# Row maxima as minima of negated, scaled scores, two last DVE results through PSUM, and an incidence matrix turned by DMA

## The diff under test

The mask is added to the scores, and the sum multiplied by minus the scale in the same DVE instruction, whose minimum over the row is then the bias of the exponential; the separate DVE instruction that made the bias, its semaphore and its wait go. The exponential of one head waits for its own minimum only. The last sum's first half, and the reciprocal ahead of the degree product, are written to the PSUM bank and read from there; the bank of the last product is released one instruction later. The incidence matrix is turned by four DMA transposes a batch on SyncE's queue, instead of 16 PE transposes and four ACT copies. The three sets of order strings are replaced by one set, used for all parts.

```diff
 ORDER = {
     "FA": {                 # all three kinds of part now hold the strings of the new "FAB"
...
     "FAB": {
-        "sp": ("JJJJXTXTTTTTTTTTTTTTTTOOBOO"),
-        "pool": ("KWKKKGFWFBWWBBWBBFWBWWFOOFOO"),
-        "act": ("VVVEEQHEEVQJHQJJEEHEEJFEFGEFHHFFEQEZHQFEEQHFFFBZZZFBBEEHFEEBBBBHBFBEEBHEFBFFBEHEEFHF"
-                "FFFEEHEEHFFBFFBEFEBHFFEFEBHBBBFOFOFOFFO"),
-        "dve": ("VMMVIMMIVQMMLVIQMMQMKIBMKFIKLFBFBMBMBKBFBLIMBMQBFIMQMFQFFFFFFNLIMMFIBMBMFBMBBBIMLIMF"
-                "BBBMBFFFFFIFFFMNMBLBBBBIBMMIBBBMLMFFMMFIFIBNFBFFLFFFFFFFFFFNBFBBFBBBBBFF"),
-        "pe": ("VVSVSQSVQJSQJBSJKKJKSFFBPFFBKBFQPSZQQSFPPFSFFZZZFBBSFPSBBBBBSFPPSFFFPBBBPSBFPFFFSPFF"
-                "FSFBPFBFPFFBBFFFFBBPPBPFBBFBFF"),
+        "sp": ("JJJJXXTTFFFFTTTTTTTTTTTTTTOOBOO"),
+        "pool": ("KWKKKFWGFBWWBBBWBFWBWWFOOFOO"),
+        "act": ("VVEVEHVEEQEQJHQJEEEJHJEEHGHEFEQHEQZEQHFEFEFFBZZZFBBHEFEBEBHBBEBHBFBFEBFEBFEHEFHFFFFE"
+                "EHFEEFFBFHBBEFEFEFFHEHBBBBFOFFOFOFO"),
+        "dve": ("VMVMMVMMMVLQQMMQMMKFBKFBLFKBMMKBBBBBMLMBQMMFQQFFFFFFFFNMMLFBBMMFMBMBBBLFBBBMFFFBFFFF"
+                "FBMBMNMBLBBBBBBMMMFFLFMFMBBNFFMFFLFFFFFFFFFBNBBFBBFBBBFF"),
+        "pe": ("VVSVSVSQJQSQJSBKJKSJBKKBBPQSZQQSPFPPFSFFFZZZFBBSFBBSBBBPFSFFFPSBBPPBBPSFFPFFPSFFFFSB"
+                "BPFFFFBPBFFFFBBPPBPFBBFBFF"),
...
+            def ht(b, t):                                       # SyncE
+
+                sp.wait_ge(hmat_done, b.nth(1, 1))
+                sp.sem_inc(sp_went, 1)
+                if b.before().exists():
+                    sp.wait_ge(ready["x1"], b.before().nth(4, 4))
+                    sp.sem_inc(sp_went, 1)
+                sp.dma_start_transpose(htm[:, :, t * P:(t + 1) * P], hmat[:, t, :]).then_inc(hturned, 16)
...
-                act.activation(escale[:, b.slot], mcol8[:], ACT.Copy, scale=DIM_HEAD ** -0.5).then_inc(mask_done, 1)
+                act.activation(escale[:, b.slot], mcol8[:], ACT.Copy, scale=-DIM_HEAD ** -0.5).then_inc(mask_done, 1)
...
-            def ht(b, t):
-                act.wait_ge(ready["ht"], b.nth(4, t + 1))
-                act.activation(htm[:, t, :], bank_of(b, "ht", t).bitcast(F16)[:, 0:NODES], ACT.Copy)\
-                    .then_inc(by_act["ht"], 1)
...
-                act.wait_ge(nbias_done, b.nth(PAIR_TILES, k + 1))
+                act.wait_ge(by_dve["max"], b.nth(2 * PAIR_TILES, g + 1))
...
-                act.activation(rows[:, slot, e, :], rows[:, slot, e, :], ACT.Exp, bias=nbias[:, slot, e:e + 1],
-                               scale=escale[:, b.slot, t:t + 1],
+                act.activation(rows[:, slot, e, :], rows[:, slot, e, :], ACT.Exp, bias=lowest[:, slot, e:e + 1],
+                               scale=-1.0,
...
-                dve.tensor_tensor_reduce(rows[:, slot, e, :], psS[b.nth(2 * PAIR_TILES, g) % 3][:], mbias[:, b.slot], 1.0, -3.4e38,
-                                         ALU.add, ALU.max, smax[:, slot, e:e + 1]).then_inc(by_dve["max"], 1)
-
-            def bias(b, k):
-
-                t, slot = k % NT, b.nth(PAIR_TILES, k) % ROW_SLOTS
-                dve.wait_ge(by_dve["max"], b.nth(2 * PAIR_TILES, 2 * k + 2))
-                dve.tensor_scalar(nbias[:, slot], smax[:, slot], escale[:, b.slot, t:t + 1], -1.0, ALU.mult,
-                                  ALU.mult).then_inc(nbias_done, 1)
+                dve.tensor_tensor_reduce(rows[:, slot, e, :], psS[b.nth(2 * PAIR_TILES, g) % 3][:], mbias[:, b.slot],
+                                         escale[:, b.slot, k % NT:k % NT + 1], 3.4e38,
+                                         ALU.add, ALU.min, lowest[:, slot, e:e + 1]).then_inc(by_dve["max"], 1)
...
-                dve.reciprocal(rden[:, s], bank_of(b, "o2", t)[:, D:D + 1]).then_inc(rden_done, 1)
+                dve.reciprocal(bank_of(b, "o2", t)[:, D + 1:D + 2], bank_of(b, "o2", t)[:, D:D + 1]).then_inc(rden_done, 1)
...
-                dve.tensor_tensor(rden[:, s], rden[:, s], deg[:, b.index % 3, s], ALU.mult).then_inc(rden_done, 1)
+                dve.tensor_tensor(rden[:, s], bank_of(b, "o2", t)[:, D + 1:D + 2], deg[:, b.index % 3, s], ALU.mult)\
+                    .then_inc(rden_done, 1)
...
-                dve.scalar_tensor_tensor(hb[:, t, :], bank_of(b, "agg", t)[:, 0:D], rdeg[:, b.index % 3, t:t + 1],
+                dve.scalar_tensor_tensor(bank_of(b, "agg", t)[:, 0:D], bank_of(b, "agg", t)[:, 0:D], rdeg[:, b.index % 3, t:t + 1],
                                          hb[:, t, :], ALU.mult, ALU.add).then_inc(by_dve["agg"], 1)
...
-                dve.scalar_tensor_tensor(hb[:, t, :], hb[:, t, :], 0.0, xb[:, t, :], ALU.max, ALU.add)\
+                dve.scalar_tensor_tensor(hb[:, t, :], bank_of(b, "agg", t)[:, 0:D], 0.0, xb[:, t, :], ALU.max, ALU.add)\
                     .then_inc(sum_done, 1)
...
-            def ht(b, t):
-                pe.wait_ge(hmat_done, b.nth(1, 1))
-                out_ = claim(b, "F", "ht", t).bitcast(F16)
-                for i in range(NT):
-                    last = pe.transpose(out_[:, i * P:(i + 1) * P], hmat[:, i, t * P:(t + 1) * P], ident16[:])
-                last.then_inc(ready["ht"], 1)
-
             def dn(b):
-                pe.wait_ge(by_act["ht"], b.nth(4, 4))
+                pe.wait_ge(hturned, b.nth(64, 64))
```

More of the change, by code:

```diff
@@ L87 @@
     "M": ("A", tiles("max", 2 * PAIR_TILES)),
-    "I": ("A", tiles("bias", PAIR_TILES)),
     "E": ("A", tiles("exp", 2 * PAIR_TILES)),
@@ L139 @@
     },
 }
-BANK_USES = {"ht", "dn", "m", "u", "w1", "gt", "z", "m2", "x1", "h1t", "qk", "v",
+BANK_USES = {"dn", "m", "u", "w1", "gt", "z", "m2", "x1", "h1t", "qk", "v",
              "zv", "gz", "wo", "at", "sb", "h2t", "y", "o2", "h3t", "zp", "agg"}
@@ L199, in gnn_kernel @@
         ident = sb("ident", [P, P])
-        ident16 = sb("ident16", [P, P], F16)
         ones = sb("ones", [P, P])
@@ L254, in gnn_kernel @@
         rows = sb("rows", [P, ROW_SLOTS, 2, NODES])
-        smax = sb("smax", [P, ROW_SLOTS, 2])
-        nbias = sb("nbias", [P, ROW_SLOTS, 2])
+        lowest = sb("lowest", [P, ROW_SLOTS, 2])
         pieces = sb("pieces", [P, PIECE_SLOTS, 2, 2, NODES], F16)
@@ L308, in gnn_kernel @@
         ready = {n: sem(f"{n}_ready") for n in sorted(PRODUCTS)}
-        by_act = {n: sem(f"{n}_act") for n in ("ht", "m", "u", "gt", "z", "m2", "h1t", "qk", "v",
+        by_act = {n: sem(f"{n}_act") for n in ("m", "u", "gt", "z", "m2", "h1t", "qk", "v",
                                               "zv", "at", "gexp", "sb", "h2t", "y", "h3t", "zp")}
@@ L318, in gnn_kernel @@
         binv_done = sem("binv_done")
+        hturned = sem("hturned")
         dn_step = sem("dn_step")
@@ L332, in gnn_kernel @@
         shared_done = sem("shared_done")
-        nbias_done = sem("nbias_done")
         exp_done = sem("exp_done")
@@ L347, in gnn_kernel @@
         sum_done = sem("sum_done")
-        freed = {"ht": (by_act, 4), "dn": (by_dve, 1), "m": (by_dve, 4), "u": (by_dve, 2),
+        freed = {"dn": (by_dve, 1), "m": (by_dve, 4), "u": (by_dve, 2),
                  "w1": (by_dve, 4), "gt": (by_act, 4), "z": (by_dve, 4), "m2": (by_dve, 4),
@@ L354, in gnn_kernel @@
                  "y": (by_dve, 4), "o2": (by_dve, 4), "h3t": (by_dve, 2), "zp": (by_act, 4),
-                 "agg": (by_dve, 4)}
+                 "agg": ({"agg": sum_done}, 4)}
         def use_number(name, where):
@@ L488, in store @@
                 sp.dma_start(out[b.index].rearrange("(t p) d -> p t d", p=P), hb[:]).then_inc(out_stored, 16)
-            walk("sp", {("F", "load_adj"): load_adj, ("F", "load_x"): load_x, ("A", "turn"): turn, ("A", "orow"): oturn,
+            walk("sp", {("F", "load_adj"): load_adj, ("F", "load_x"): load_x, ("F", "ht"): ht, ("A", "turn"): turn, ("A", "orow"): oturn,
                            ("B", "load_adj"): load_adjb, ("B", "store"): store})
@@ L507, in _ @@
             pool.wait_ge(s_const, 7)
-            pool.tensor_copy(ident16[:], ident[:]).then_inc(s_const, 1)
             def ln_scales(name, chain):
@@ L613, in mask @@
                 if not b.before().exists():
-                    act.wait_ge(s_const, 8)
+                    act.wait_ge(s_const, 7)
                 act.wait_ge(mask_in, b.nth(32, 32))
@@ L617, in mask @@
                     act.wait_ge(by_dve["max"], b.before(2).nth(2 * PAIR_TILES, 2 * PAIR_TILES))
-                    act.wait_ge(nbias_done, b.before(2).nth(PAIR_TILES, PAIR_TILES))
                 act.activation(mbias[:, b.slot], mrow8[:], ACT.Identity, bias=unmask[:], scale=MASKED).then_inc(mask_done, 1)
-                act.activation(escale[:, b.slot], mcol8[:], ACT.Copy, scale=DIM_HEAD ** -0.5).then_inc(mask_done, 1)
+                act.activation(escale[:, b.slot], mcol8[:], ACT.Copy, scale=-DIM_HEAD ** -0.5).then_inc(mask_done, 1)
                 act.wait_ge(adj_in, b.nth(32, 32))
@@ L822, in _ @@
             walk("act", {
-                ("F", "mask"): mask, ("F", "ht"): ht, ("F", "h0"): h0, ("F", "m"): m, ("F", "u"): u,
```

(9 more changed lines are left out.)

## The computation

```python
h = relu(layernorm(x));  H = (adj != 0);  Dn = 1 / (H @ adj[0]);  Be = 1 / H.sum(0)
m = Be * (H.T @ (h @ W1.T));  h = layernorm(relu(Dn * (H @ m) + b1));  ...   # again with W2; x += result + h
dots = where(mask_i & mask_j, q @ k.T * 64 ** -0.5, -big)
attn = softmax(dots) * 0.33 + 0.33 * adj + 0.33 * exp(-adj);  x = x + attn @ v @ W_out + b_out
A = exp(leaky(tanh((s_i + s_j) / 8) * 8)) * adj;  x = x + (A / A.sum(-1)) * adj.sum(-1) @ h @ w
agg = (adj @ h) / max(adj.sum(-1), 1e-6);  x = x + relu(concat(h, agg) @ W3.T)
```

## The kernel as it stood

| | before |
|---|---|
| time, median of 3 | 1996.66 us (1991.42 to 1997.31) |
| profiled execution: its time, its span | 1991.16 us, 1989.4 us |
| PE / weight loads / DVE busy | 1852.2 / 1269.4 / 1476.1 us (93 / 64 / 74%) |
| ACT / POOL busy | 1557.5 / 808.8 us (78 / 41%) |
| DMA queue of SyncE, share of 16 engines | 54.6% |
| DMA transposes of the attention pieces, issue to landing | 512 times, median 3.2 us |
| chain that ended last: PE / ACT / DVE | 64 / 13 / 12% |

### Its profile

One profiled execution on the slowest core, in us unless ns is written; L12 is line 12 of the kernel. 1 busy time (PEld: TensorE's weight loads), 2 busy tenths in 40 slices (PEclk: granted clock), 3 DMA queues, 4 the chain that ended last, 5 costly groups with the idle time before them and its releaser, 6 DMA issues.

```text
span 1989.4 us, 46615 instructions
## 1 busy us (share of the span) xinstructions
PE 1852.2 (93%) x16542; PEld 1269.4 (64%) x16542; DVE 1476.1 (74%) x3708; ACT 1557.5 (78%) x3065; POOL 808.8 (41%) x733
## 2 busy tenths in 40 slices
PE   4588999999999999999999999999999999999766
PEld 3346676666766666666766666676666667676554
DVE  4486887868687786868788786878878687887622
ACT  3487897979798797979889797978979797897722
POOL 2132534535343443534353353545345354434321
PEclk9899999999999999999999999999999999999888
DMA  5146656575475656556565655546565565656520
GB/s 126 33 70 112 137 93 134 92 126 107 90 139 94 140 91 140 86 103 129 86 145 92 140 88 123 105 84 142 97 140 91 124 104 83 143 99 116 103 64 11
DMA packets 671988, 210.07 MB, mean 106 GB/s; under 512 B 634640, under 2 KB 654736, under 8 KB 671760
## 3 DMA queue, kind: packets, MB, share of 16 engines
q1 hardware_dynamic: 671760, 207.09, 54.6%
HBM read 47.62 MB, written 8.39 MB: 28 GB/s over the span
## 4 chain that ended last, share of the span: by engine, by line
PE 64%; ACT 13%; DVE 12%; issue 7%; SPq 1%; POOL 1%; DMA 1%; ACTq 0%; DVEq 0%; POOLq 0%
PE bank L1181 18%; PE psS L1309 6%; PE bank L1336 6%; PE bank L1243 5%; PE psO L1327 5%; PE bank L1389 5%; ACT rows L737 4%; PE bank L1345 4%; PE bank L1261 3%; DVE pieces L1021 2%; DVE rden L1082 2%; PE bank L1271 2%; PE bank L1353 2%; PE bank L1208 2%; DVE xb L1084 1%
## 5 line engine op out<-in xcount | busy, mean ns | idle before, releaser
L554 POOL TENSOR_TENSOR pieces<-rows,pieces 128x1024 f16<-128x1024 f32 x128 | 273.6, 2137 | 407.8 <-ACT pieces L750 407.8
L737 ACT ACTIVATE rows<-rows,nbias,escale 128x512 f32<-128x512 f32 x512 | 411.4, 806 | 8.9 <-DVE nbias L1014 8.8
L1007 DVE CUSTOM_DVE_ANT_0 rows<-psS,mbias 128x512 f32<-128x512 f32 x512 | 342.0, 685 | 54.2 <-PE psS L1309 26.7
L750 ACT ACTIVATE pieces<-rows 128x1024 f16<-128x1024 f32 x256 | 267.9, 1053 | 2.5
L1327 PEld LDWEIGHTS psO<-vs,pt 128*128 128x128 f16 x6144 | 205.4, 98 | 40.9 <-issue 14.1
L1327 PE MATMUL psO<-vs,pt 128*128 128x64 f16 x6144 | 214.4, 193 | 3.0 <-DMA pt<-pieces 2.6
L1309 PE MATMUL psS<-qk 64*128 64x512 f16 x1536 | 210.4, 379 | 6.7 <-DVE smax L1007 5.9
L1181 PE MATMUL bank<-cols,wqks 128*128 128x512 f16 x768 | 185.1, 385 | 3.7 <-DVE cols L992 2.8
L548 POOL TENSOR_TENSOR th<-th,adjb 128x512 f32<-128x512 f32 x64 | 91.0, 1431 | 217.6 <-ACT th L767 217.6
L1021 DVE TENSOR_TENSOR pieces<-rows,pieces 128x1024 f16<-128x1024 f32 x128 | 157.4, 1229 | 16.6 <-ACT pieces L750 16.6
L572 POOL TENSOR_TENSOR th<-th,adjb 128x512 f32<-128x512 f32 x64 | 87.3, 1366 | 120.3 <-ACT th L801 120.3
(11 more groups left out here) (183 smaller groups left out, 4139.9 us busy)
## 6 DMA issues: line engine op xcount, KB each, us to landing
rbuf<-in_adj_dram SPq DMA_DIRECT2D x16, 1024.0 KB, 6.3
adjb<-in_adj_dram SPq DMA_DIRECT2D x64, 256.0 KB, 3.5
xs<-in_x_dram SPq DMA_DIRECT2D x16, 512.0 KB, 4.8
pt<-pieces SPq DMA_TRANSPOSE x512, 3.2
out_dram<-hb SPq DMA_DIRECT2D x16, 512.0 KB, 3.2
mrow<-in_nodemask_dram SPq DMA_DIRECT2D x16, 64.0 KB, 7.2
th<-in_L_gnn_W_dram SPq DMA_DIRECT2D x2, 512.0 KB, 9.1
adjb<-in_L_gnn_W_qkv_dram SPq DMA_DIRECT2D x4, 256.0 KB, 5.2
```

The lines of the kernel that those rows point to most:

```text
L554: pool.tensor_tensor(pieces[:, n % PIECE_SLOTS, 1], rows[:, n % ROW_SLOTS], pieces[:, n % PIECE_SLOTS, 0], ALU.subtract).then_inc(low_done ...
L737: act.activation(rows[:, slot, e, :], rows[:, slot, e, :], ACT.Exp, bias=nbias[:, slot, e:e + 1], scale=escale[:, b.slot, t:t + 1], accum_ ...
L750: act.activation(pieces[:, n % PIECE_SLOTS, 0], rows[:, n % ROW_SLOTS], ACT.Copy).then_inc(high_done, 1)
L1007: dve.tensor_tensor_reduce(rows[:, slot, e, :], psS[b.nth(2 * PAIR_TILES, g) % 3][:], mbias[:, b.slot], 1.0, -3.4e38, ALU.add, ALU.max, sm ...
```

## On the chip

The kernel now needs 1.6% less time.

| | before | changed |
|---|---|---|
| time, median | 1994.67 us (1991.42 to 1997.31, 4 executions) | 1963.51 us (1959.52 to 1966.11, 4 executions) |
| profiled execution: its time, its span | 1991.16, 1989.4 us | 1959.52, 1957.8 us |
| PE / DVE / ACT busy | 1852.2 / 1476.1 / 1557.5 us | 1833.8 / 1405.8 / 1474.6 us |
| DMA queue of SyncE, share of 16 engines | 54.6% | 59.0% |
| mean granted TensorE clock | 0.979 | 0.976 |

The ratio is 0.9843, 95% interval 0.9816 to 0.987: faster by 31 us.

What follows compares the result with a forecast made beforehand. PE was taken to bound the steady part. From 1996.7 us, 17 for the transposes and 14 for bank waits were subtracted and 2 added for the edges: 1968 us, range 1948 to 1993 us.

Steps and rivals of the forecast that it cites:

- PE bounds the steady part: Between 840 and 1440 us PE is busy for 590.32 of 600 us; DVE, ACT and DMA queues have room.
- The PE transposes are worth 14.5 to 19.7 us, about 17: Removing the incidence matrix's PE transposes, 16 a batch and 256 in all, saves that much PE time.
- DVE loses about 120 us: Dropping the bias instruction (74 us) and cheaper degree products and last sums shorten DVE, none by itself on PE's path.
- About 14 of the 21.7 us of waits for the bank go: In 14 batches PE's transposes wait for a bank the DVE update reads; about 14 us was expected to go.
- The degree product gets cheaper because it reads one operand from PSUM: On DVE, from 596 ns to nearer 475 ns and less, some 0.4 us less each, 64 times.
- The last sum, priced for the same reason: On DVE, 865 ns; with one operand from PSUM, some 0.4 us less each, 64 times.
- under the new order too: The expected loss of about 14 us of PE's bank waits, with shorter DVE work, would also hold in the new order.
- The two outer orders and the start cost 2 us net: A less fitting order at 1800 to 1900 us and transposes queued behind weight loads at the start may cost 2 us.
- The way to the other side: Incidence transposes delay attention turns on the in-order queue; PE waits 3 us in 16 batches; 2040 us; slower, chance 0.09.

## Looking back

### Why the prediction was right, and where its steps missed

The main cause of the 31 us: PE, the bounding engine (590.3 of 600 us busy before), lost 1.55 us in each of 14 batches, 21.7 us, to a PSUM bank whose reader on VectorE stood behind a product of one number per partition that took 1.9 us instead of 0.16. Its two operands were in SBUF while POOL ran a subtraction that reads SBUF, and it ended when POOL ended. With the reciprocal alone put into PSUM in the kernel before, the time fell by 24 us, from 1993.6 to 1969.7; with the reciprocal alone put back into SBUF in the changed kernel, it rose from 1963.5 to 1990.6 us. So in the changed kernel that one operand carries 27 of the 31 us. It is not the only cure: the minima alone in the kernel before shifted the product to before POOL's start and gave 1958.3 us, which cannot be told from the whole change (ratios to the kernel before 0.9817, 0.9792 to 0.9842, and 0.9843, 0.9816 to 0.987). With the new orders the minima do not do this: the kernel that measured 1990.6 us has them, and two products a batch are held for 1.29 and 1.56 us. The edits' gains do not add.

The Trainium skill says the same in SBUF — State Buffer, section "Who interferes with whom": "A DVE instruction with two SBUF inputs contends with a GpSimd instruction that reads SBUF", and whichever comes first keeps the port for the whole instruction. The traces agree: 1.91 us, held to POOL's end, with the product second; 0.16 us where the product had ended before POOL began; and 0.16 us inside the POOL instruction with one operand in PSUM.

Point by point:

- PE bounds the steady part: right. PE was busy for 586.6 to 599.8 of the 600 us from 840 to 1440 us in every kernel measured, DVE for at most 478 and ACT for at most 506.
- The PE transposes are worth 14.5 to 19.7 us, about 17: wrong, and the largest error. I took their busy time. Between ends of successive matmuls they cost 1.00 us a batch, 16 us in all, and turning by DMA alone made the kernel only about 4 us faster: in the full parts of its trace 4.8 us were won. Of 1.00 us a batch 0.65 came back in the products that follow, 0.24 of it as a wait for a bank, the rest without a wait that the trace names. 6.2 us were lost in the first two parts, where the turns queue behind the weights' loads and PE starts its first big products later (3.7 us in the changed kernel). How large that loss is in another execution is uncertain: two kernels with the same first two parts differ there by 3.7 us.
- DVE loses about 120 us: it lost 70. The sum left out that the instruction on the scores, now with the scale from SBUF, takes 60 ns more, 512 times, 31 us.
- About 14 of the 21.7 us of waits for the bank go: right in the place, too small. All of them went.
- The degree product gets cheaper because it reads one operand from PSUM, "nearer to the 475 ns and less": wrong as a reason. Its 596 ns was the mean of products of 160 ns and of some at 1.9 us, and the 14 of 1.9 us were exactly those in front of the waits. The last sum, priced for the same reason, also had a shortest time before (408 ns) as low as after (411); its long ones went as well. A look at minimum and maximum, not at the mean, would have turned 14 us into 22 and named the cause.
- The shorter VectorE work lets the wait go "under the new order too": not so. With the shorter work and the new orders but the operand in SBUF, PE waits 18.5 us for the bank again. On the old orders the shorter work of the minima was enough.
- The two outer orders and the start cost 2 us net: near by luck. The first two parts lost 9.4 us and the last two won 6.3. With the DMA turns the first two parts ended later in every trace (203.4 to 210.6 us against 198.9 to 201.5 without them). Whether the new order adds to it is not settled: with the old order for the first two parts they took 207.1 us together instead of 208.3, less than the 3.7 us by which two kernels with the same first two parts differ. In the second part the granted TensorE clock was 0.91 in the changed kernel against 0.96 before, which goes with the loss; what set it off, and why the end became shorter, stays open.
- The way to the other side, turns of the incidence matrix that hold back the attention's turns by 3 us a batch: it exists and is small. PE's matmuls wait 5.9 us for turned pieces between 240 and 1770 us of the changed kernel; with the turns alone on the old orders there was no such wait.

The sum, 1968 us, came out 4.5 us above the measured 1963.5. That is so close by luck: 13 us too much for the transposes (17 against 4) nearly made up for what was given too little to the held product (14 against 24 to 27). The bound and the place of the wait were right, its cause and the two sizes were not.

### What to carry to other kernels

When a small instruction has a mean several times that of its neighbours, look at its minimum and maximum and at what the other engines do in the long ones: a product of 128 numbers held a PE-bound kernel for 1.55 us a batch. The operand in PSUM ended the hold under the old order (24 us) and under the new one (27 us); the minima alone ended it by 0.3 us of timing, and under the new orders that timing was lost again. And an instruction taken from the bounding engine is worth what the engine's next wait leaves of it, less what its replacement does at the edges: 16 us of PE time gave 4.

### What the runs showed of the hardware

- A held VectorE product can pass from one POOL instruction to the next. With the reciprocal back in SBUF in the changed kernel, one started while a POOL subtraction was ending and took 1.29 us, to the end of the following POOL product:

```profile
961.02 2.13 POOL L559 TENSOR_TENSOR pieces<-rows,pieces 128x1024 f16<-128x1024 f32 x1
...
963.11 1.29 DVE L1075 TENSOR_TENSOR rden<-rden,deg 128x1 f32<-128x1 f32 x1
963.12 1.27 POOL L577 TENSOR_TENSOR th<-th,adjb 128x512 f32<-128x512 f32 x1
```

- A per-partition scale has its price on both engines. The instruction on the scores went from a median of 685 to 745 ns with the scale read from SBUF (and a minimum in place of the maximum); the exponential went from 803 to 715 ns with a constant scale. The Trainium skill, ScalarE: Activation LUTs, section "What ACT_TABLE_LOAD costs", gives about 93 ns for each such operand of an ACTIVATE; the 88 ns here agree.
- A DMA transpose of 128x512 16-bit numbers within SBUF landed 2.4 us after its issue (median), one of 128x1024 in 3.2 us in the kernel before and 3.3 in the changed one, where the DMA share had risen from 0.58 to 0.64.
